# Second attention, nine batches: the negated row maxima are split into bf16 parts on GpSimd

### What is the reference?

```python
def _L1_attn_ref(x, Wqkv, bqkv, Wout, bout, Wgate, bgate, pos_bias):
    ...
    scores = jnp.einsum('bhnd,bhond->bhno', q, K_all) * scale
    scores = scores + pos_bias.T[None, :, None, :]
    invalid = n_idx[:, None] < offs[None, :]
    scores = jnp.where(invalid[None, None], -jnp.inf, scores)
    alpha = jax.nn.softmax(scores, axis=-1)
    out = jnp.einsum('bhno,bhond->bhnd', alpha, V_all)
    flat = out.transpose(0, 2, 1, 3).reshape(B, N, D)
    gate = jax.nn.sigmoid(x @ Wgate.T + bgate)
    return flat * gate @ Wout.T + bout
```

### What does the change do?

For `m` from 1 to 9 VectorE's `negate` ends after the reductions to `smax`. GpSimd does the rest in five instructions instead of four, since it forms the negated maxima in f32 first: negate, copy to bf16, subtract, copy to bf16, subtract. They stand in its program behind `power` and `gather0` of the same half step. The batches 0 and 10 to 15 stay on VectorE.

```diff
+        def neg_base(m):
+
+            return 3 * m + min(max(m - 1, 0), 9)
+
+        def negated_on_pool(m):
+
+            return 0 < m < 10
...
+            def negate(m):
+
+                pool.wait_ge(combined, 4 * (m + 1))
+                pool.wait_ge(negT_ps, m)
+                pool.tensor_scalar(mrest[:], smax[:], -1.0, None, ALU.mult).then_inc(neg_step, 1)
+                pool.wait_ge(neg_step, 4 * m)
+                pool.tensor_copy(mparts[:, :, 0, :], mrest[:]).then_inc(neg_step, 1)
+                pool.wait_ge(neg_step, 4 * m + 1)
+                pool.tensor_tensor(mrest[:], mrest[:], mparts[:, :, 0, :], ALU.subtract).then_inc(neg_step, 1)
+                pool.wait_ge(neg_step, 4 * m + 2)
+                pool.tensor_copy(mparts[:, :, 1, :], mrest[:]).then_inc(neg_step, 1)
+                pool.wait_ge(neg_step, 4 * m + 3)
+                pool.tensor_tensor(mparts[:, :, 2, :], mrest[:], mparts[:, :, 1, :], ALU.subtract).then_inc(neg_done, 1)
...
                 if s + 2 < 2 * NS:
                     low(s + 2)
-                for step in (2 * at + 3, 2 * at + 4):
+                for u, step in enumerate((2 * at + 3, 2 * at + 4)):
                     if step < NS:
                         power(NS + step)
                         if step + 2 < NS:
                             gather0(step + 2)
+                    if negated_on_pool(2 * at + 1 + u):
+                        negate(2 * at + 1 + u)
...
+                if negated_on_pool(m):
+                    return
                 dve.wait_ge(combined, 4 * (m + 1))
                 if m:
                     dve.wait_ge(negT_ps, m)
                 dve.tensor_scalar(mparts[:, :, 0, :], smax[:], -1.0, None, ALU.mult).then_inc(neg_step, 1)
-                dve.wait_ge(neg_step, 3 * m + 1)
+                dve.wait_ge(neg_step, neg_base(m) + 1)
...
```

More of the change, by code:

```diff
@@ L999, in negate @@
                 dve.tensor_scalar(mparts[:, :, 0, :], smax[:], -1.0, None, ALU.mult).then_inc(neg_step, 1)
-                dve.wait_ge(neg_step, 3 * m + 1)
+                dve.wait_ge(neg_step, neg_base(m) + 1)
                 dve.scalar_tensor_tensor(out=mrest[:], in0=smax[:], scalar=-1.0, in1=mparts[:, :, 0, :], op0=ALU.mult,
                                          op1=ALU.subtract).then_inc(neg_step, 1)
-                dve.wait_ge(neg_step, 3 * m + 2)
+                dve.wait_ge(neg_step, neg_base(m) + 2)
                 dve.tensor_copy(mparts[:, :, 1, :], mrest[:]).then_inc(neg_step, 1)
-                dve.wait_ge(neg_step, 3 * m + 3)
+                dve.wait_ge(neg_step, neg_base(m) + 3)
                 dve.tensor_tensor(mparts[:, :, 2, :], mrest[:], mparts[:, :, 1, :], ALU.subtract).then_inc(neg_done, 1)
```

### Where does the old version spend its time?

How to read it: one execution, slowest core, us unless ns; L and a number is a source line. 1 busy time by engine, 2 the same in 40 slices (tenths; PEclk the granted TensorE clock), 3 DMA queues, 4 the chain that set the end, 5 groups by cost and what they waited for, 6 DMA issues and landing times.

```text
span 963.0 us, 21737 instructions
## 1 busy us (share of the span) xinstructions
PE 716.9 (74%) x8338; PEld 519.0 (54%) x8338; DVE 587.3 (61%) x1443; ACT 363.7 (38%) x600; POOL 307.3 (32%) x313
## 2 busy tenths in 40 slices
PE   4576578486746778687977767787589999999970
PEld 2354355355523455555654545565368888886640
DVE  5466888656843597968788888988512222221432
ACT  4576354445521334332432323333233333333320
POOL 7133088832352232201010106775000000004775
PEclk8668797889955588776787978878799999999995
DMA  7899737486139225243333324521126666661222
GB/s 200 193 209 220 137 86 172 124 213 133 47 86 190 62 48 147 76 100 101 53 84 58 78 50 116 105 70 45 56 66 196 189 186 195 191 202 58 85 74 74
DMA packets 103565, 114.98 MB, mean 119 GB/s; under 512 B 12014, under 2 KB 90332, under 8 KB 100316
## 3 DMA queue, kind: packets, MB, share of 16 engines
q1 hardware_dynamic: 96060, 97.05, 41.6%
q0 software_dynamic: 7424, 16.79, 5.9%
HBM read 72.47 MB, written 46.18 MB: 123 GB/s over the span
## 4 chain that ended last, share of the span: by engine, by line
PE 28%; DVE 23%; POOL 14%; DMA 12%; issue 10%; SPq 8%; ACT 4%; POOLq 0%; DVEq 0%; ACTq 0%
POOL tables L650 6%; DVE wide_all L972 6%; DMA tables<-in_L_ffn_w 5%; PE psN L2013 4%; POOL x_slots L547 4%; PE psS L1578 4%; PE psN L1615 3%; DVE granules L981 3%; DMA tables<-scr_line 2%; PE psA L1530 2%; SPq L335 2%; PE psS L1818 2%; ACT XN L1260 2%; DMA qs<-mT 2%; PE psS L1824 1%
## 5 line engine op out<-in xcount | busy, mean ns | idle before, releaser
L1437 ACT ACTIVATE wide_all<-wide_all 128x1024 f32<-128x1024 f32 x80 | 84.5, 1057 | 205.7 <-DVE wide_all L972 193.1
L1578 PE MATMUL psS<-qs,ks 48*64 48x256 bf16 (+7 forms) x2048 | 119.7, 262 | 47.2 <-DVE wide_all L972 33.4
L1578 PEld LDWEIGHTS psS<-qs,ks 48*64 48x64 bf16 (+1 forms) x2048 | 96.8, 122 | 90.7 <-DVE wide_all L972 40.8
L712 DVE SCALAR_TENSOR_TENSOR wide_all<-wide_all,cap 128x1024 f32<-128x1024 f32 x80 | 104.6, 1326 | 47.8 <-ACT wide_all L1305 46.4
L650 POOL DMA_INDIRECT tables<-y_slots,slots_at x64 | 61.1, 954 | 227.5 <-DMA y_slots<-tables 208.3
L1615 PE MATMUL psN<-wide_all,vals 128*32 128x192 f32 (+3 forms) x2048 | 110.6, 355 | 21.7 <-DVE wide_all L712 15.7
L1305 ACT ACTIVATE wide_all<-psS 128x1024 f32<-128x1024 f32 x80 | 80.8, 1022 | 60.3 <-PE psS L1578 59.1
L972 DVE TENSOR_TENSOR wide_all<-psS,tables 128x512 f32<-128x512 f32 (+2 forms) x192 | 86.3, 505 | 27.0 <-PE psS L1578 27.0
L1500 ACT ACTIVATE wide_all<-psS,tables 128x256 f32<-128x256 f32 x160 | 62.8, 474 | 104.3 <-PE psS L2003 52.7
L1615 PEld LDWEIGHTS psN<-wide_all,vals 128*32 128x32 f32 x2048 | 63.3, 126 | 57.4 <-DVE wide_all L712 17.0
L505 POOL CAST q_parts<-q_rest 128x512 bf16<-128x512 f32 x16 | 10.8, 674 | 241.7 <-DVE q_rest L698 188.6
(11 more groups left out here) (247 smaller groups left out, 1153.4 us busy)
## 6 DMA issues: line engine op xcount, KB each, us to landing
tables<-in_L_ffn_w SPq DMA_DIRECT2D x80, 256.0 KB, 2.8
qs<-scr_q SPq DMA_DIRECT2D x32, 384.0 KB, 5.5
ks<-scr_k SPq DMA_DIRECT2D x32, 384.0 KB, 9.8
scr_q<-q_parts SPq DMA_DIRECT2D x32, 192.0 KB
scr_k<-k_parts SPq DMA_DIRECT2D x32, 192.0 KB
tables<-x_slots SPq DMA_DIRECT2D x40, 128.0 KB, 2.2
y_slots<-tables SPq DMA_DIRECT2D x40, 128.0 KB, 2.8
scr_q<-q_parts SPq DMA_DIRECT2D x32, 128.0 KB
```

The lines of the kernel that those rows point to most:

```text
L712: dve.scalar_tensor_tensor(out=to, in0=to, scalar=CLIP_LO, in1=top, op0=ALU.max, op1=ALU.min).then_inc(clipped, 1)
L1437: act.activation(probs[i], probs[i], ACT.Exp).then_inc(exp_done, 1)
L1578: last = pe.matmul(ps[r:r + BLK, w, at:at + width], kb[r:r + rows, p, t0 + BLK * b:t0 + BLK * (b + 1)], qb[r:r + rows, p, t0 + BLK * b:t0 ...
```

### How long did it take before?

| | before |
|---|---|
| median of 3 (lowest to highest) | 963.07 us (962.39 to 965.37) |
| profiled execution: time, span | 964.8 us, 963.0 us |
| busy over the span: PE, DVE, ACT, POOL | 716.9, 587.3, 363.7, 307.3 us |
| 315 to 360 us: PE, DVE, ACT, POOL busy | 33.69, 32.85, 16.96, 13.45 us |
| 360 to 405 us | 35.11, 36.68, 16.30, 13.34 us |
| 450 to 495 us | 38.78, 35.39, 16.86, 3.53 us |
| granted clock in those three stretches | 0.73, 0.77, 0.75 |
| DVE L999, L1001, L1004, L1006, mean of one | 181, 192, 192, 192 ns |

### Did it help?

Change in run time: +0.86%.

| | before | after |
|---|---|---|
| median of 20 runs each | 962.89 us | 970.41 us |
| ratio, 95% interval | | 1.0086 [1.0067, 1.0105] |
| profiled execution: span | 963.0 us | 971.4 us |
| busy: PE, DVE, POOL | 716.9, 587.3, 307.3 us | 716.8, 583.0, 318.3 us |

By the ratio the kernel is slower by 0.86%, about 8.3 us; the two medians lie 7.5 us apart. VectorE has 4.3 us less to do, GpSimd 11 us more, TensorE the same.

What follows compares the result with a forecast made beforehand. In the second attention VectorE and TensorE were taken to hold each other up. TensorE's 7.7 us of later starts, less 1.2 us absorbed and 2.5 us of VectorE relief, gave +4.0 us: 967.1 us, range 961.0 to 971.0.

Steps and rivals of the forecast that it cites:

- The waits behind the gathers: In the first three moved batches, TensorE starts about 3.6, 2.4 and 1.7 us later behind GpSimd's four gathers, 7.7 in all.
- Some 1.2 us of the waits absorbed: Of the 7.7 us by which TensorE starts later in the first three moved batches, some 1.2 us may be absorbed.
- Relief of VectorE worth 2.5 us in the batches from the fourth on: For six batches, half of the 0.85 us a batch that VectorE is spared counts: 2.5 us.
- Relief in full for all nine batches, 7.7 us, and short waits, 959 us, as the way to the other side: VectorE's relief counts fully, -7.7 us; gathers delay less than half as forecast; 959 us. Faster by over 0.3%: 0.2.
- The rival that GpSimd working beside VectorE slows it: Set beside an experiment, without a chance: it costs in every moved batch; negation ahead of the gathers stays at 1.005 or more.

### Why the direction was forecast and the size was not

The forecast was 4.0 us slower, 967.1 us in a range of 961.0 to 971.0. Measured were 8.3 us by the ratio (1.0086, interval 1.0067 to 1.0105), twice as much. On the 963.07 us from which the forecast started that makes 971.4 us, just above the range; the median itself, 970.41 us, lies just inside. The gap of 4.3 us is made of 2.5 us of relief and 1.2 us of absorption that did not come, and of waits that were 0.6 us longer than forecast. **The main cause of the slowdown is an order of work in one queue:** GpSimd runs its instructions one after another, and in three of the nine batches, 1 to 3, four gathers stood ahead of the negation. TensorE transposes the split maxima for the score product (the turned maxima), and it stood there for 4.28, 2.38 and 1.64 us, 8.30 us in all. With the negation put ahead of the gathers and nothing else changed, the kernel took 961.69 us, 0.9999 of the kernel before (0.9954 to 1.0044). With nothing moved from VectorE and only such waits added behind the gathers, it took 971.04 us, 1.0068 of it (1.0042 to 1.0095), for 7.89 us of waits.

- *The waits behind the gathers: right.* The forecast had 3.6, 2.4 and 1.7 us, 7.7 in all, from the end of the gathers, an estimate of 1.5 us for the chain, and the moment at which TensorE came to the turned maxima. The chain took 1.54 us.
- *Some 1.2 us of the waits absorbed: wrong, as far as the traces show; the forecast gave no reason for it.* VectorE waits for the score unit (one fifth of a batch's scores, computed by TensorE) right behind the turned maxima, and stood for 4.15 us there in batch 1. The way from batch 0's turned maxima to batch 4's grew from 103.48 to 111.59 us, 8.11 us for 8.30 us of waits, and with the waits alone by 10.22 us for 7.89 us. This holds for the sum only: the four steps of that way grew by 1.54, 3.29, 2.18 and 1.10 us for waits of 4.28, 2.38, 1.64 and 0 us, and the first of them ran at a granted clock of 0.67 before and 0.71 after.
- *Relief of VectorE worth 2.5 us in the batches from the fourth on: wrong, in the changed kernel it was worth nothing, and it is the largest part of the miss.* With batches 1 to 3 alone on GpSimd the stretch from batch 4 to batch 10 took 145.42 us, and with batches 4 to 9 there as well 145.34 us, although VectorE was busy for 3.86 us less. The forecast looked for the hidden time only at the last table addition, where it counted a wait in ten of 15 batches, and gave half of the saving without a further reason. The trace before has such a wait in 11 of 15, and in five of the six batches 4 to 9, of 0.72 to 1.58 us each against 0.85 us saved, so half was too much even there. The wait that takes the saving stands nearer, right behind the negation, where VectorE adds the out projection that TensorE is still computing: idle time ahead of it was 3.1 us before, 4.5 us with batches 1 to 3 alone on GpSimd, and 9.4 us with all nine. Before the change that instruction showed no idle time in five of the eight batches in which it stands behind a moved negation (batches 2 to 9): the negation ended at about the same moment as TensorE's product, as in batch 8 below. So no idle time in a trace doesn't mean that the engine is the one that sets the time.
- *Relief in full for all nine batches, 7.7 us, and short waits, 959 us, as the way to the other side: it did not come.* With all nine on GpSimd and the negation ahead of the gathers TensorE waited for 1.03 us in batch 1 and 0.96 us in batch 6; 7.7 us of relief less these 2.0 us would give a ratio of 0.994. Measured was 0.9999, interval 0.9954 to 1.0044.

This is how the saving ends, at batch 8 in the kernel before:

```profile
514.96 1.22 PE L1624 MATMUL psA<-wT,heads 128*128 128x128 f32 x4
...
516.25 0.19 DVE L1006 TENSOR_TENSOR mparts<-mrest,mparts 128x32 bf16<-128x32 f32 x1
516.36 0.42 DVE L743 TENSOR_TENSOR X<-X,psA 128x256 f32<-128x256 f32 x1
```

and in the kernel after, where the negation is gone from VectorE:

```profile
523.13 1.22 PE L1650 MATMUL psA<-wT,heads 128*128 128x128 f32 x4
...
524.38 0.42 DVE L767 TENSOR_TENSOR X<-X,psA 128x256 f32<-128x256 f32 x1 [0.65 <-PE psA L1650]
```

From the start of TensorE's product to VectorE's addition are 1.40 us before and 1.25 us after. Of 0.85 us only 0.15 moved the addition, and what follows waits for TensorE again: the step from batch 8 to batch 9 is 25.03 us before and 25.01 us after.

The rival that GpSimd working beside VectorE slows it wasn't borne out. The Trainium skill ("Perfetto Trace Analysis", Optimizing Scalar/DVE Operations) warns that the two share a read port of SBUF, so that moving work between them might not help. Here moving it did not help, but for another reason: the three parts of a table addition took 1.34 us beside the running chain (batch 8) and 1.35 us without it, and with the negation ahead of the gathers the kernel is level with the one before.

What stays open: the ratio of 1.0086 and the 8.30 us of waits agree, but single executions differ by a few microseconds, and the granted clock differs between them, so it isn't shown that each microsecond of wait costs exactly one. With the waits alone made 7.37 us longer, the median rose by 8.89 us and the way from batch 0 to batch 4 by 5.38 us.

Nor is it shown that the relief is worth nothing in a kernel without the waits. With batches 4 to 9 alone on GpSimd the ratio was 0.9982, and its interval of 0.9956 to 1.0007 allows the 2.5 us of the forecast. From batch 4 to 7 the profiled execution of that kernel took 70.78 us, that of the kernel with the negation ahead of the gathers 71.13 us, and that of the kernel before 76.04 us, but at different granted clocks (0.93, 0.92 and 0.66 from batch 5 to 6), and no run here tells relief and clock apart. From batch 7 to 10 the three took 71.81, 71.86 and 71.86 us: there the traces show no gain from the relief.

### What carries over to other kernels?

An instruction moved to an idle engine takes its place in that engine's queue: read what stands ahead of it there in each iteration, when that ends, and when the consumer comes. Gathers that start 1.26 us apart made GpSimd, busy for less than a third of that stretch before the change (13.45 of 45 us), 3.25 us late, and putting the short urgent work ahead of the long patient work took the loss away. Before counting relief on the busy engine, look at the next thing it does: if that needs a result that another engine finishes at about the same moment, the saving can end there, even if the trace shows no idle time yet.

### What did the runs show of the hardware?

Small elementwise work is not much dearer on GpSimd than on VectorE here: a 128x32 subtraction took 245 to 246 ns against 192 ns, a 128x32 cast 210 to 212 ns against 192 ns. The chain is 1.54 us against 0.85 us mostly because it has one instruction more (306 ns) and some 0.08 us between two instructions, where VectorE has 0.03 to 0.04 us.

Single executions of these kernels differ in TensorE's granted clock. After the wait of 4.28 us it lay between the two levels (1.2 and 2.4 GHz) but near the lower one: 0.54 of full speed from 349.73 to 354.90 us in the kernel after. The wait isn't needed for a low clock there: over the whole step from batch 1 to 2 it was 0.63 in the kernel after, and 0.64 with batches 4 to 9 alone on GpSimd, where TensorE waited for 0.17 us. Between batches 5 and 6 the profiled execution of the kernel before had a mean of 0.66 and took 21.54 us, that of the change 0.77 and 19.21 us. With the wait alone, and so without any relief of VectorE, the same step took 19.28 us at 0.77, so those 2.3 us are no gain of the change. A gain or loss of this size in one step of one trace has to be held against the clock first.
